# Counting-sort ranks taken by masked copies, a sixteen-seat ring of adjacency one-hots, one ranking moved inside a diffusion, and fewer scatter pieces beside the choice

**Profiler page.** The page is one execution under the profiler, slowest core; times in us unless marked ns, Lnnn a source line. Parts: engine busy times, 40 slices in busy tenths (PEclk is TensorE's granted clock), DMA queues, the critical chain, the costliest instruction groups (busy, mean ns, idle before and its releaser), DMA issues. The chain is left out here.

```text
span 2400.0 us, 25874 instructions
## 1 busy us (share of the span) xinstructions
PE 1619.6 (67%) x6741; PEld 846.0 (35%) x6781; DVE 1670.9 (70%) x2945; ACT 747.4 (31%) x3438; POOL 1212.3 (51%) x1117
## 2 busy tenths in 40 slices
PE   6797899589332999938579876593049998116652
PEld 3343344344131566514234353241014443114431
DVE  7998962976964122225289999985879998747775
ACT  4137734421000111101067777664000000004542
POOL 0067777850067677734167667652025553046652
PEclk9898999589755999978799999897559999557885
DMA  4000000000051476530288888877028995138883
GB/s 149 0 2 2 2 2 1 2 6 1 0 211 54 158 246 222 156 88 3 91 288 283 271 272 276 265 230 160 0 107 300 309 312 180 45 106 303 312 296 135
DMA packets 139857, 350.60 MB, mean 146 GB/s; under 512 B 36015, under 2 KB 36271, under 8 KB 139338
## 3 DMA queue, kind: packets, MB, share of 16 engines
q0 software_dynamic: 69760, 178.12, 24.6%
q1 hardware_dynamic: 69978, 171.09, 20.6%
HBM read 290.84 MB, written 58.28 MB: 145 GB/s over the span
## 5 line engine op out<-in xcount | busy, mean ns | idle before, releaser
L600 POOL DMA_INDIRECT edge_low<-final_low,l_low_at x264 | 307.5, 1165 | 206.5 <-DVE l_low_at L889 126.4
L422 POOL DMA_INDIRECT edge_final<-final_low,final_at_i x264 | 270.2, 1023 | 261.4 <-PEq L262 134.6
L1495 POOL DMA_INDIRECT score_left<-gat_left,k_src_i x272 | 300.5, 1105 | 149.5 <-issue 57.1
L1615 ACT ACTIVATE score_spare<-score_prod 128x65 f32<-128x65 f32 x1088 | 262.6, 243 | 62.2 <-DVE score_prod L1659 61.8
L1598 PE MATMUL score_z<-gats_nxr,score_hot 128*128 x790 | 202.5, 396 | 106.0 <-DVE score_prod L1655 94.8
L1811 POOL DMA_INDIRECT agg_left<-gat_left,k_src_i x136 | 134.4, 988 | 237.3 <-ACTq L1794 138.7
L1844 PE MATMUL agg_acc<-agg_wx,agg_to 128*128 128x512 f32 x544 | 236.2, 597 | 0.0
L1615 ACT ACTIVATION_READ_ACCUMULATOR score_spare<-score_prod 128x1 f32 x1088 | 203.4, 187 | 0.0
L1655 DVE TENSOR_TENSOR score_prod<-score_left,score_z 128x1024 f32<-128x1024 f32 x136 | 165.3, 1216 | 41.9 <-DMA score_left<-gat_left,k_src_i 22.8
L1824 DVE TENSOR_TENSOR agg_wx<-agg_left,gat_alpha 128x1024 f32<-128x1024 f32 x136 | 165.9, 1220 | 6.6 <-DMA agg_left<-gat_left,k_src_i 6.6
L1659 DVE TENSOR_TENSOR score_prod<-score_prod,gats_att 128x1024 f32<-128x1024 f32 x136 | 165.4, 1216 | 0.0
(11 more groups left out here) (532 smaller groups left out, 3135.4 us busy)
## 6 DMA issues: line engine op xcount, KB each, us to landing
gat_kept<-score_left SPq DMA_DIRECT2D x68, 520.0 KB, 4.4
agg_left<-gat_kept SPq DMA_DIRECT2D x68, 520.0 KB, 4.2
moew_w<-in_L_ffn_W SPq DMA_DIRECT2D x16, 2048.0 KB
sig_w<-in_tile_table SPq DMA_DIRECT2D x8, 2048.0 KB
score_row<-edge_local SPq DMA_DIRECT2D x34, 256.0 KB, 5.1
tile_out<-tile_y SPq DMA_DIRECT2D x24, 256.0 KB, 5.6
score_left<-gat_left,k_src_i POOLq DMA_INDIRECT x272, 4.8
edge_low<-final_low,l_low_at POOLq DMA_INDIRECT x264, 2.1
```

Source lines behind the costliest of these rows:

```text
L422: pool.indirect_dma_start(out=self.table, out_offset=bass.IndirectOffsetOnAxis(ap=self.at_i[:, c:c + 1], axis=0), in_=self.low[:, c, :], i ...
L600: pool.indirect_dma_start(out=low_t, out_offset=bass.IndirectOffsetOnAxis(ap=low_at[:, c:c + 1], axis=0), in_=low[:, c, :], in_offset=None ...
L1495: pool.indirect_dma_start(out=left[:, n % RING, u, :], out_offset=None, in_=table, in_offset=bass.IndirectOffsetOnAxis(ap=k.src_i[:, LOT * ...
L1615: i = act.activation(spare[:, h, :], prod[:, n % PRODS, 1, h, :], ACT.Copy, accum_out=alpha[:, out(n, 1)][:, h:h + 1])
```

**Timings so far.**

| what | value |
|---|---|
| median of 3 runs | 2404.07 us (2400.82 to 2408.84) |
| the profiled execution's own time | 2401.69 us |
| its span | 2400.0 us, mean granted TensorE clock 0.843 |
| PE busy | 1619.6 us (67%) |
| VectorE (DVE) busy | 1670.9 us (70%) |
| ScalarE (ACT) busy | 747.4 us (31%) |
| GpSimd (POOL) busy | 1212.3 us (51%) |

**Computes.**

```python
# edge_index = stack([src, dst]), 32768 edges over 1024 nodes
h = xn @ W + b
adj = zeros((N, N)); adj[row, col] = 1; adj[col, row] = 1; adj = adj + eye(N)
adj = adj / maximum(adj.sum(axis=1, keepdims=True), 1.0)
out = diffusion_weights[0] * h
cur = h
for i in range(3):
    cur = adj @ cur
    out = out + diffusion_weights[i + 1] * cur
x = x + relu(out) + mix(xn)          # mix: q, k, v, softmaxes, context, two more products
x = x + expert_choice_ffn(layernorm(x))
...
x = x + gat(layernorm(x)) + ...      # layer 1 reads the edges sorted by destination
```

**Patch.** The slot of an edge was found by 32 VectorE operations, one for each digit, that add an offset to the running count and mask it, and one reduction over all 32. Now ScalarE adds the offsets, and 32 chained predicated copies on VectorE pick the slot from the shifted counts. The ring of adjacency one-hots grows from 8 to 16 batches (4 + 4 + 4 + 2 + 2 seats in five buffers). The one-hots and scans of the `high` ranking go inside the second and third diffusion, its sums ahead of tile 21 of 24, and its picks between the last five tiles. GpSimd scatters 44 columns in the choice instead of 56, and 24 instead of 22 beside each expert.

```diff
-    def __init__(self, m, name, cols, hot, run):
+    def __init__(self, m, name, cols, hot, *runs):
         self.cols = cols
         self.hot = hot[:, 0:R * cols].rearrange("p (q n) -> p q n", n=cols)
-        self.run = run[:, 0:R * cols].rearrange("p (q n) -> p q n", n=cols)
-        self.flat_hot, self.flat_run = hot[:, 0:R * cols], run[:, 0:R * cols]
+        self.flat_hot = hot[:, 0:R * cols]
+        self.spans, self.runs, at = [], [], 0
+        for run in runs:
+            some = min(R - at, run.shape[1] // cols)
+            self.spans.append((at, at + some))
+            self.runs.append(run[:, 0:some * cols])
+            at += some
+        assert at == R
...
-    def counts(self, dve, k, digit):
+    def running(self, q):
+
+        for (a, b), run in zip(self.spans, self.runs):
+            if a <= q < b:
+                return run[:, (q - a) * self.cols:(q - a + 1) * self.cols]
+
+    def hots(self, dve, digit):
 
         c = self.chain(dve)
         for q in range(R):
             c.mark(dve.tensor_scalar(self.hot[:, q, :], digit[:, :], float(q), None, ALU.is_equal))
         c.mark(dve.memset(self.upto[:, 0:1], 0.0))
         dve.wait_ge(self.steps, c.n)
-        c.then(dve.tensor_tensor_scan(self.flat_run, self.flat_hot, k.ones[:, 0:1].broadcast_to([P, R * self.cols]), 0.0, ALU.add, ALU.mult))
-        c.then(dve.tensor_copy(self.upto[:, 1:R + 1], self.run[:, :, self.cols - 1]))
+        self.marked = c.n
+
+    def runup(self, dve, k, i):
+
+        c = self.chain(dve)
+        (a, b), run = self.spans[i], self.runs[i]
+        c.then(dve.tensor_tensor_scan(run, self.flat_hot[:, a * self.cols:b * self.cols],
+                                      k.ones[:, 0:1].broadcast_to([P, (b - a) * self.cols]), self.upto[:, a:a + 1], ALU.add, ALU.mult))
+        c.then(dve.tensor_copy(self.upto[:, a + 1:b + 1], run.rearrange("p (q n) -> p q n", n=self.cols)[:, :, self.cols - 1]))
+        self.marked = c.n
+
+    def tally(self, dve):
+
         dve.tensor_tensor(self.count[:, :], self.upto[:, 1:R + 1], self.upto[:, 0:R], ALU.subtract).then_inc(self.counted, 1)
-        self.marked = c.n
+
+    def counts(self, dve, k, digit):
+
+        self.hots(dve, digit)
+        for i in range(len(self.runs)):
+            self.runup(dve, k, i)
+        self.tally(dve)
...
-    def slots(self, dve, bank, slot):
+    def offsets(self, dve, bank, slot):
 
         c = self.chain(dve)
         c.then(dve.tensor_tensor(self.offset[:, :], self.base[:, :], bank[:, 0:R], ALU.add))
-        c.then(dve.scalar_tensor_tensor(self.offset[:, :], self.offset[:, :], -1.0, self.upto[:, 0:R], ALU.add, ALU.subtract))
+        dve.scalar_tensor_tensor(self.offset[:, :], self.offset[:, :], -1.0, self.upto[:, 0:R], ALU.add, ALU.subtract).then_inc(self.based, 1)
+        c.then(dve.memset(slot[:, :], 0.0))
+        self.marked = c.n
+
+    def pick(self, dve, slot, first, last):
+
+        c = self.chain(dve)
+        for q in range(first, last):
+            dve.wait_ge(self.shifted, q + 1)
+            c.then(dve.copy_predicated(slot[:, :], self.hot[:, q, :].bitcast(mybir.dt.int16), self.running(q)))
+        self.marked = c.n
+
+    def slots(self, dve, bank, slot):
+
+        self.offsets(dve, bank, slot)
+        self.pick(dve, slot, 0, R)
+
+    def shift(self, act):
+
+        act.wait_ge(self.based, 1)
         for q in range(R):
-            dve.scalar_tensor_tensor(self.run[:, q, :], self.run[:, q, :], self.offset[:, q:q + 1], self.hot[:, q, :],
-                                     ALU.add, ALU.mult).then_inc(self.shifted, 1)
-        dve.wait_ge(self.shifted, R)
-        c.then(dve.tensor_reduce(slot[:, :], self.flat_run.rearrange("p (q n) -> p n q", n=self.cols), AX.X, ALU.add))
-        self.marked = c.n
+            act.activation(self.running(q), self.running(q), ACT.Identity, bias=self.offset[:, q:q + 1]).then_inc(self.shifted, 1)
...
-            rings = [z.bitcast(BF16).rearrange("p (r s u d) -> p r s u d", r=4, s=2, u=BATCH)
-                     for z in (kt[:, :, :].rearrange("p c n -> p (c n)"), rows(1))]
-            hot_row = lambda t: rings[t % 8 // 4][:, t % 4, 0, :, :]
-            hot_col = lambda t: rings[t % 8 // 4][:, t % 4, 1, :, :]
+            flat = lambda z: z.rearrange("p c n -> p (c n)")
+            homes = [z.bitcast(BF16).rearrange("p (r s u d) -> p r s u d", s=2, u=BATCH, d=P)
+                     for z in (flat(kt[:, :, :]), rows(1), flat(xn[:, :, :]), flat(w[:, 4, :, :]), pre[:, :])]
+            seats = [home[:, r, :, :, :] for home in homes for r in range(home.shape[1])]
+            AHEAD = len(seats)
+            hot_row = lambda t: seats[t % AHEAD][:, 0, :, :]
+            hot_col = lambda t: seats[t % AHEAD][:, 1, :, :]
...
-            stage = area[:, 16384:16384 + 4 * D].rearrange("p (i d) -> p i d", d=D)
-            rest = area[:, 16384 + 4 * D:16384 + 6 * D].rearrange("p (i d) -> p i d", d=D)
-            run2, hot2 = area[:, 6144:6144 + R * CH], area[:, 6144 + R * CH:6144 + R * CH + R * CH // 2].bitcast(BF16)
-            highs = Ranks(mb, "high", CH, hot2, run2)
+            stage = area[:, 20480 - 6 * D:20480 - 2 * D].rearrange("p (i d) -> p i d", d=D)
+            rest = area[:, 20480 - 2 * D:20480].rearrange("p (i d) -> p i d", d=D)
+            hot2, left2 = area[:, 12288:12288 + R * CH // 2].bitcast(BF16), area[:, 12288 + R * CH // 2:20480 - 6 * D]
+            highs = Ranks(mb, "high", CH, hot2, xn[:, :, :].rearrange("p t d -> p (t d)"), xt[:, :, :].rearrange("p c n -> p (c n)"), left2)
             hslot_i, hpart_i = low_at, k.dst_i[:, 0:CH]
...
                 for n in range(2 * KD):
+                    if n == 6:
+                        lows.sums(pe, k, small[:, 2 * R:4 * R])
                     banks.make(pe, lambda bank: accumulate(pe, bank[:, :], [
...
-                lows.sums(pe, k, small[:, 2 * R:4 * R])
...
+                    if n == 3 * NT - 3:
+                        pe.wait_ge(gfree[7], 2)
+                        highs.sums(pe, k, gbank[7])
+                    if n == 3 * NT - 1:
+                        pe.wait_ge(highs.based, 1)
...
-                pe.wait_ge(gfree[0], 3)
-                highs.sums(pe, k, gbank[0])
...
+                bucket.shift(act)
...
+                    if n == 6:
+                        lows.shift(act)
...
-                    if t >= 8:
-                        act.wait_ge(used, t - 7)
+                    if t >= AHEAD:
+                        act.wait_ge(used, t - AHEAD + 1)
...
-                    aim(n)
+                    for t in range(n * AHEAD // NT, (n + 1) * AHEAD // NT):
+                        aim(t)
...
+                highs.shift(act)
...
-                for t in range(8):
+                for t in range(AHEAD):
...
+                    if n == NT:
+                        dve.wait_ge(low_in, 16)
+                        c.then(dve.tensor_scalar(hpart_i[:, :], low[:, :, 1], -1.0, None, ALU.add))
+                        c.then(dve.tensor_scalar(hpart_i[:, :], hpart_i[:, :], R.bit_length() - 1, None, ALU.arith_shift_right))
+                        c.then(dve.tensor_copy(digit[:, :], hpart_i[:, :]))
+                        highs.hots(dve, digit)
+                    if n == NT + 3:
+                        highs.runup(dve, k, 0)
+                for j in range(1, len(highs.runs)):
+                    highs.runup(dve, k, j)
+                highs.tally(dve)
...
-                dve.wait_ge(low_in, 16)
-                c.then(dve.tensor_scalar(hpart_i[:, :], low[:, :, 1], -1.0, None, ALU.add))
-                c.then(dve.tensor_scalar(hpart_i[:, :], hpart_i[:, :], R.bit_length() - 1, None, ALU.arith_shift_right))
-                c.then(dve.tensor_copy(digit[:, :], hpart_i[:, :]))
-                highs.counts(dve, k, digit)
...
+                    if i == NT - 6:
+                        highs.packed(dve, k, gbank[7])
+                        highs.grouped(dve, k, final.gend, shift)
+                        highs.offsets(dve, gbank[7], slot)
+                    if i > NT - 6:
+                        highs.pick(dve, slot, (i - NT + 5) * R // 5, (i - NT + 6) * R // 5)
...
-                final.scatter(pool, 56)
+                final.scatter(pool, 44)
...
-                    final.scatter(pool, 22)
+                    final.scatter(pool, 24)
```

More of the change, by code:

```diff
@@ L324, in __init__ @@
         self.size_i = m.sb(f"{name}_size_i", [P, R], I32)
-        self.steps, self.counted, self.summed, self.shifted, self.ready = (m.sem(f"{name}_{x}") for x in (
-            "steps", "counted", "summed", "shifted", "ready"))
+        self.steps, self.counted, self.summed, self.based, self.shifted, self.ready = (m.sem(f"{name}_{x}") for x in (
+            "steps", "counted", "summed", "based", "shifted", "ready"))
         self.marked = 0
@@ L811, in _ @@
                     act.activation(parts[:, 0, 0, n, :], h[:, n, :], ACT.Copy).then_inc(h_hi, 1)
-                for t in range(8, NBA // BATCH):
```

(10 more changed lines are left out.)

**Predicted.** Different engines were taken to bind at the four parts: VectorE, PE waiting on VectorE, GpSimd's queue, ScalarE's shifts. Gains 25 + 15 + 13 + 5 = 58 us take 2404 to 2346 us, 2328 to 2364 in 8 of 10 cases.

**Outcome.** Change in run time: -1.5%.

The kernel after the change takes 2368.76 us (median of 4 runs, 2364.95 to 2370.2) beside 2403.27 us of the kernel before on the same chip: a ratio of 0.9853, 95% interval 0.9833 to 0.9872, so 34.5 us less, where 57 to 58 us had been forecast. The profiled execution has a span of 2363.2 us (before 2400.0), at a mean granted clock of 0.845 (before 0.843).

What follows compares the result with a forecast made beforehand.

Steps and rivals of the forecast that it cites:

- The step that failed: Beside each expert: two more scatter columns fit in GpSimd's slack, so no cost was counted for them.
- End of layer 0: High ranking after the last diffusion tile: picks and tile work outlast PE by about 10 us instead of 35; gain 25 us.
- Adjacency one-hots: Adjacency stage: PE waits on VectorE; eight more batches made before the mix ends, 17 us of work; 15 us counted.
- Expert choice: PE idles 30.7 us for gathered rows queued behind GpSimd's scatters; twelve fewer at 1.12 us gain 13 us.
- Bucket and low rankings: Low ranking ready some 22 us sooner, but ScalarE's shifts delay evictions and placing waits on VectorE's rate; 5 us counted.
- The rival: A chained predicated copy of 264 columns takes about 2 us; kernel slower, near 2455 us; chance of slower 0.03.

**Why the prediction was wrong: a slack that was not there.**

**The cause of the outcome.** The kernel became 34.5 us faster, 2368.8 us in place of 2403.3. It was 53.8 us ahead when TensorE ended its last product of the experts, and 17.2 us of that were lost right there, as GpSimd, with two more scatter columns beside each expert, ended its work 24.3 us behind TensorE and no longer 7.1.

**The cause of the miss.** Forecast were 2346 us (2328 to 2364), measured 2368.8. A column is one indirect scatter of 128 edges by GpSimd. Twelve columns were taken from the expert choice and two added beside each of eight experts. The step that failed put the two at nothing, as they would fit in GpSimd's slack. A busy share of 74% beside the experts (118.6 of 160 us, kernel before) looks like slack, but from the second expert on there was none. A column costs GpSimd 1.26 us: 0.96 us busy and 0.30 us between two instructions, which no busy share counts. With 22 columns an expert's gathers, columns and adds come round every 34.3 us, with 24 every 36.8 us, while TensorE's work for an expert takes 33.3 us. TensorE is not slowed by it, as its rows are gathered one expert ahead; GpSimd falls behind by 3.5 us an expert instead of 1.0, and the adds of the last expert end 24.3 us behind the last product instead of 7.1 us. That is 17.2 of the 23.5 us by which the gain fell short of 58; 4.2 are missing from the four parts below, and the last 2 lie within the spread of the runs. The changed kernel with 22 columns put back took 2350.1 us, inside the range forecast. The kernel before with only these numbers changed took 2403.4 us against 2402.5: the choice's gain and the experts' loss cancel.

**The cause of what was gained.** Up to the last product of the experts the changed kernel is 53.8 us ahead, against a sum of 58 (the four parts below give 54.1, and the diffusions themselves take 0.3 us more):

- End of layer 0, forecast 25 us, measured 22.3. The mechanism was right: the last ranking, uncovered before, is shortened and partly hidden. From the last diffusion product to the layernorm it takes 12.3 us instead of 34.6. With the ranking put back behind the diffusions, but with its 32 masked copies kept, it takes 22.6: 12 us come from the copies in place of masked adds and reduction (a copy of 264 columns takes 0.46 us), 10 us from the place. A copy is no cheaper than a masked add: one starts every 0.49 us where an add started every 0.41 (13.0 us for 32). What the copies save is the reduction of 15.2 us behind the adds. With the ranking put back the kernel took 2373.4 us, 4.6 to 7 us more and not 10: in the traces the last diffusion product comes 2.1 us sooner with it (602.5 against 604.6), so that the layernorm is only 8.1 us later.
- Adjacency one-hots, forecast 15 us, measured 12.5. Eight more batches, 16 us of VectorE's work at one every 2.00 us, are ready when the products start. TensorE, at a granted clock of 0.50 there, then becomes the slower engine, and VectorE waits 5.2 us for it at the end. With eight seats in place of sixteen the kernel took 2379.5 us, and the stage 12.8 us more. Only part of TensorE's idle time in this stage was a wait for one-hots: of 30.2 us before, 18.8 are left with sixteen seats, all of them pauses of 1.1 us ahead of each second batch.
- Expert choice, forecast 13 us, measured 16.2. The forecast priced a column at its busy time of 1.12 us; with what lies between two, 56 columns took 82.8 us and 44 took 67.0, so that twelve are worth 15.7. It is the same oversight as in the step that failed, with the sign turned. The kernel before with only the column numbers changed has its first gather 18.5 us sooner, 1.65 of them there before this stage, which bears the gain out. The choice itself is now ready at 704.5 us and the last of the 44 columns ends at 705.2, so that fewer columns there would give under 1 us more (an estimate from these two moments).
- Bucket and low rankings, forecast 5 us, measured 3.1, of 19.6 us by which the low ranking is sooner. TensorE's wait of 16.4 us for the counts of the low ranking fell to 1.8, but it now waits 14.0 us on ScalarE, whose 32 shifts stand ahead of its evictions, and the placing, with its six buffers, waits on VectorE as long as before (20.8 us, 20.1 before). No run took these apart; this is read from the traces alone. The 3.1 us are also from one pair of executions: the changed kernel with 22 columns, with the ranking behind the diffusions and with eight seats, all the same up to there, ended the mix 4.6 to 5.2 us ahead of the kernel before, near the 5 forecast.

**The rival** that the forecast named, a masked copy of 2 us, did not come about: it is 0.45 to 0.46 us, 0.49 from the start of one to the start of the next.

The 36.5 us that are left behind the experts come through to the end (36.8 us in the profiled executions, 34.5 us in the medians).

**What to carry to other kernels.**

An engine's busy share is not its load where many short instructions leave a gap each: take the start-to-start time of one, multiply by the count, and compare that round with the round of the engine that is thought to be the bottleneck. A helper that runs longer per round than the main engine falls behind unseen, since a queue one round deep hides it, and the whole lag is paid once, at the end of the loop; so look there for the last instruction of each engine. When background work is moved, give it to the stage whose own work outlasts it: here 16 columns more in a block of some 70 us of products made no engine wait, and two more beside each expert cost 17 us.

**What the hardware showed beside this.**

GpSimd's indirect scatters are held up while VectorE runs comparisons with two tensors as input. The kernel after, 113 to 133 us, GpSimd and VectorE:

```profile
114.20 8.69 DVE L953 TENSOR_TENSOR l0a_big<-k_iota,l0a_pre 128x8192 bf16<-128x8192 f16 x1
114.84 8.89 POOL L647 DMA_INDIRECT edge_low<-final_low,l_low_at  x1 [0.30 <-issue]
122.81 8.69 DVE L955 TENSOR_TENSOR l0a_big<-k_iota,l_digit 128x8192 bf16<-128x8192 f16 x1
124.04 8.29 POOL L647 DMA_INDIRECT edge_low<-final_low,l_low_at  x1 [0.30 <-issue]
132.64 0.96 POOL L647 DMA_INDIRECT edge_low<-final_low,l_low_at  x1 [0.30 <-issue]
```

The same kernel, beside a reduction of the same length that reads one tensor:

```profile
477.50 8.69 DVE L1043 TENSOR_REDUCE l_rs<-l0b_adj 128x8 f32<-128x8192 bf16 x1
477.97 0.96 POOL L647 DMA_INDIRECT edge_low<-final_low,l_low_at  x1 [0.30 <-issue]
```

A scatter that takes 0.96 us otherwise, beside the reduction too, takes 8.89 and 8.29 us beside two comparisons of 8.69 us, and one takes 1.70 us beside each pair of one-hot comparisons in the adjacency stage (one scatter every 2.00 us, as VectorE makes one batch). That it is the two inputs and not something else in these instructions was not tried. The Trainium skill, "SBUF — State Buffer", section "Who interferes with whom", says that such an operation contends with a GpSimd instruction that reads SBUF, which agrees; it also infers that a tensor_tensor takes only the read side of the shared ports and leaves descriptor generation alone. These indirect scatters, which read their indices from SBUF, are held up all the same (8.89 us); whether the reading of the indices or the making of descriptors waits, no run here separates.
